# The mixing stage's instruction order on VectorE and GpSimd

### What is the reference?

```python
def _mlstm_head(q, k, v, ig, fg, eps=1e-06):
    ...
    d = jnp.exp(log_d - m)
    c = q @ (k.T / jnp.sqrt(dh)) * d
    n = jnp.maximum(jnp.sum(c, axis=-1, keepdims=True), jnp.exp(-m))
    return c / (n + eps) @ v
...
var = jnp.mean(jnp.square(h.astype(jnp.float32)), axis=-1, keepdims=True)
h = (h * jax.lax.rsqrt(var + 1e-06)).astype(h.dtype) * (1.0 + rms_scale)
...
x = x + _L0_xattn_ref(_layernorm(x, axis=-1), ctx_1024, ctx_1024, ...)
x = x + _L0_ffn_ref(_layernorm(x, axis=-1), ...)
```

### Which lines change?

Three lists are reordered; no operation is added or removed. On GpSimd, `root` of batch t-1 comes before `scale_bias` of batch t-2. On ScalarE, `decays(1)` comes before `normalise`. On VectorE, `weigh(2)` and the second moment come first, with the older batch's `residual` just before the last operation of the second moment, then `stats`, `low_part`, `moments`, and `weigh(3)` last.

```diff
@@ GpSimd, mix_step
                     pool.tensor_tensor(y2, y1[:], rms[:], ALU.mult).then_inc(y2_p, 1)
-                    scale_bias(var3_v, t - 2, mv3, ve3[:], rs3[:], nb3[:], xn3_a, rs3_p)
                 if mid:
                     root(var4_v, t - 1, v4[:], rms_eps[:], ve4[:], rs4[:], rs4_p)
+                if tail:
+                    scale_bias(var3_v, t - 2, mv3, ve3[:], rs3[:], nb3[:], xn3_a, rs3_p)
@@ ScalarE, mix_step
                 if front:
                     decays(0)
+                if front:
+                    decays(1)
                 if last:
                     normalise(t - 3, rs3, nb3, xn3, rs3_p, xn3_a)
-                if front:
-                    decays(1)
@@ VectorE, mix_step
                 if between:
                     between()
-                if tail:
-                    residual(t - 2)
                 if front:
                     weigh(2)
-                if tail:
-                    stats(t - 2, bn3)
-                    own.wait()
                 if mid:
                     dve.wait_ge(ht_mm, t)
                     ...
                     tt(n4[:], sums, rowT[rows_of(t)][:, 1, :, bass.ds((t - 1) * NH, NH)], ALU.max).then_inc(n4_v, 1)
-                    if tail:
-                        moments(bn3, mv3, var3_v)
                     dve.wait_ge(n4_v, t)
                     ...
                     own.step(dve.tensor_reduce(s4[:].rearrange("p n h -> p (n h)"), sq, AX_X, ALU.add))
+                if tail:
+                    residual(t - 2)
+                if mid:
                     dve.scalar_tensor_tensor(out=v4[:], in0=s4[:], scalar=1.0 / HD, in1=r4s[:],
                                              op0=ALU.mult, op1=ALU.mult).then_inc(var4_v, 1)
-                if front:
-                    weigh(3)
+                if tail:
+                    stats(t - 2, bn3)
+                    own.wait()
                 if last:
                     low_part(t - 3)
+                if tail:
+                    moments(bn3, mv3, var3_v)
+                if front:
+                    weigh(3)
```

More of the change, by code:

```diff
@@ L814, in mix_step @@
                     own.step(dve.tensor_reduce(s4[:].rearrange("p n h -> p (n h)"), sq, AX_X, ALU.add))
+                if tail:
+                    residual(t - 2)
+                if mid:
                     dve.scalar_tensor_tensor(out=v4[:], in0=s4[:], scalar=1.0 / HD, in1=r4s[:],
                                              op0=ALU.mult, op1=ALU.mult).then_inc(var4_v, 1)
+                if tail:
+                    stats(t - 2, bn3)
+                    own.wait()
+                if last:
+                    low_part(t - 3)
+                if tail:
+                    moments(bn3, mv3, var3_v)
                 if front:
                     weigh(3)
-                if last:
-                    low_part(t - 3)
             mix_step(0, 0, mid=False, tail=False, last=False)
```

### What did one profiled run look like?

How to read it: one execution, slowest core, us unless ns; L and a number is a source line. 1 busy time by engine, 2 the same in 40 slices (tenths; PEclk the granted TensorE clock), 3 DMA queues, 4 the chain that set the end, 5 groups by cost and what they waited for, 6 DMA issues and landing times.

```text
span 310.5 us, 6381 instructions
## 1 busy us (share of the span) xinstructions
PE 272.5 (88%) x2035; PEld 227.4 (73%) x2042; DVE 216.1 (70%) x564; ACT 159.0 (51%) x323; POOL 102.4 (33%) x169
## 2 busy tenths in 40 slices
PE   0779999999999999559879988887999999999992
PEld 0567879797887967347657877666978888888882
DVE  2794988879798891963397777765398566475654
ACT  2373867768586756614954767574322222322220
POOL 4211122131413050501034545563001544545453
PEclk9999999999999999857997999999799999999997
DMA  7990000000000000000011111000000001010101
GB/s 230 359 363 20 1 3 0 0 0 0 0 1 0 0 2 0 0 2 13 22 37 31 38 35 34 0 2 2 0 1 0 2 0 37 0 34 0 34 0 34
DMA packets 11170, 10.38 MB, mean 33 GB/s; under 512 B 1296, under 2 KB 9872, under 8 KB 11024
## 3 DMA queue, kind: packets, MB, share of 16 engines
q1 hardware_dynamic: 10720, 9.75, 9.9%
q10 hardware_dynamic: 432, 0.39, 0.5%
HBM read 9.09 MB, written 1.05 MB: 33 GB/s over the span
## 4 chain that ended last, share of the span: by engine, by line
PE 48%; DVE 22%; issue 11%; POOL 8%; ACT 6%; DMA 2%; SPq 1%; POOLq 0%; DVEq 0%; ACTq 0%
PE ps L1218 14%; PE ps L1225 9%; PE ps L1109 5%; PE ps L1036 4%; PE ps L1083 4%; POOL rs L286 3%; DVE s_max L623 3%; DMA x_res<-in_x 2%; DVE g_sub L624 2%; DVE g_max L623 2%; POOL rs L296 2%; PE ps L1260 2%; ACT g_exp L397 2%; DVE s_work L624 1%; DVE g_sub L842 1%
## 5 line engine op out<-in xcount | busy, mean ns | idle before, releaser
L553 ACT ACTIVATE g_sub<-ps 128x512 f32<-128x512 f32 x40 | 23.9, 597 | 59.4 <-PE ps L1218 59.3
L358 POOL TENSOR_TENSOR g_exp<-g_exp 128x512 f32<-128x512 f32 x27 | 34.4, 1275 | 56.7 <-DVE g_exp L928 56.7
L842 DVE TENSOR_TENSOR g_sub<-ps,g_sub 128x512 f32<-128x512 f32 x40 | 27.5, 688 | 26.1 <-ACT g_sub L553 25.7
L1225 PEld LDWEIGHTS ps<-we_d_s,g_sub 128*128 128x128 f32 x320 | 41.1, 191 | 5.6 <-issue 1.2
L1225 PE MATMUL ps<-we_d_s,g_sub 128*128 128x128 f32 x320 | 42.6, 276 | 1.0 <-DVE g_sub L842 1.0
L410 ACT ACTIVATE xn<-x_res,nb,rs 128x128 f32 (+1 forms) x48 | 20.5, 485 | 23.8 <-POOL nb L297 23.8
L294 POOL TENSOR_TENSOR nb<-mv,minus 128x2 f32<-128x2 f32 x24 | 5.1, 214 | 72.5 <-DVE mv L586 72.5
L1139 PE MATMUL ps<-qT,kTm 128*128 128x256 f32 (+1 forms) x64 | 23.4, 451 | 3.8 <-DVE eT L785 2.4
L928 DVE TENSOR_TENSOR g_exp<-ps,ctxT_s 128x512 f32<-128x512 f32 x32 | 21.8, 682 | 1.4 <-PE ps L1225 0.7
L451 ACT COPY eT<-ps 128x1024 f32<-128x1024 f32 x16 | 16.4, 1027 | 10.7 <-PE ps L1083 10.6
L303 POOL TENSOR_TENSOR xn_lo<-xnT,xn_hi 128x256 fp32r<-128x256 f32 x8 | 5.8, 729 | 46.8 <-ACT xnT L404 46.8
(11 more groups left out here) (212 smaller groups left out, 692.9 us busy)
## 6 DMA issues: line engine op xcount, KB each, us to landing
ctxT_s<-in_ctxT SPq DMA_DIRECT2D x1, 1024.0 KB, 8.9
kTm<-in_ctxT SPq DMA_DIRECT2D x32, 32.0 KB, 1.8
vv<-in_ctx SPq DMA_DIRECT2D x8, 128.0 KB, 2.2
out<-x_res SPq DMA_DIRECT2D x4, 256.0 KB, 2.3
x_res<-in_x SPq DMA_DIRECT2D x1, 896.0 KB, 7.4
we_g_s<-in_we_g SPq DMA_DIRECT2D x1, 640.0 KB, 6.4
we_u_s<-in_we_u SPq DMA_DIRECT2D x1, 640.0 KB, 7.5
we_d_s<-in_we_d SPq DMA_DIRECT2D x1, 640.0 KB, 9.3
```

What stands on the lines that cost most here:

```text
L358: pool.tensor_tensor(acc[:], acc[:] if e > 1 else yw[0][:], yw[e % 2][:], ALU.add).then_inc(acc_p, 1)
L553: act.activation(si[par][:], halves(ps0, par), ACT.Silu).then_inc(si_a, 1)
L842: tt(hh[par][:], halves(ps1, par), si[par][:], ALU.mult).then_inc(hh_v, 1)
L1225: ins = mm(ps[:, m * P:(m + 1) * P], hh[e % 2][:, m * P:(m + 1) * P], we_d[:, e, :], start=(m == 0 and not add), stop=True, skip_group_che ...
```

### How fast was the old version?

| what | value |
|---|---|
| timed runs | 309.38, 311.18, 313.21 us (median 311.18) |
| the profiled execution: span | 310.5 us |
| TensorE matmul busy | 272.5 us, 88% of the span |
| VectorE busy | 216.1 us, 70% |
| ScalarE busy | 159.0 us, 51% |
| GpSimd busy | 102.4 us, 33% |

### Did it help?

Change in run time: +2.0%.

With the change the kernel took 317.84 us (median of 4 runs, 317.48 to 318.26) against 311.32 us before (4 runs, 309.38 to 313.21): a ratio of 1.0197, 95% interval 1.0155 to 1.0240. That is +6.1 us by the ratio, +6.5 by the medians. The profiled execution took 317.75 us, with a span of 315.9 us; the span before was 310.5, so the traces have +5.4 us to explain. The mean granted clock of TensorE was lower in the trace before (0.961) than in the trace after (0.973), which makes +5.4 a low reading.

The account below looks back on a forecast made before the run. The prediction took TensorE's ring, lengthened by the later last-head weighting, as the only bound: five full steps +3.5 to +4.5 us, step 2 about 0.3, last step roughly nil, total about +4.5, so 315.5 us, range 309.5 to 319.5.

Parts of the forecast that it names:

- the path that was summed: TensorE's ring in the mixing stage, from last head's weighting through value matmuls, copies, decays: about 7.9 us instead of 7.2.
- alone sets the pace: Mixing step: TensorE's ring gets longer by +0.7 us and is the only one to set the step; GpSimd's ring gets shorter.
- by 0.1 to 0.2 us on top of its sum: ScalarE's copies in a mixing step: the layer norm's later end may hold them up some 0.1 to 0.2 us more.
- the earlier root and the later layer norm of the older batch roughly cancel: Last step, on GpSimd: gain on the root and loss on the layer norm roughly cancel, so nothing was added.
- five full steps: Full steps of the mixing stage: together +3.5 to +4.5 us, from +0.7 us each and a possible 0.1 to 0.2 more.
- step 2: Mixing step that has no low part: adds about 0.3 us (0.65 − 0.35).
- The rival that was named: GpSimd's ring really alone: 0.7 us or more of layer norm leaves each of six steps, about 306 us; faster by over 2%, 0.08.

### Why was the prediction right on the time and only half right on the cause?

**The main cause of the outcome.** The reorder made the kernel about 6 us slower (317.84 us against 311.32, ratio 1.0197) because two results that other engines wait for moved back in in-order lists. One is the last head's weighting on VectorE, which TensorE needs before the next scores and the value matmuls. The other is the older batch's layer norm on GpSimd, for which ScalarE's normalise waits, with the copies of the value matmuls behind it. In the traces the four later full steps cost 2.9 us of the 5.4, and the last step with the hand-over to the experts 3.0. With normalise alone moved behind the copies (and, after the mixing, behind one silu) the kernel took 313.81 instead of 317.84 us; with the last weighting alone put back directly behind the second moment 317.92, no gain; with both 309.94, 0.6% less than before (interval 0.4 to 0.8).

**Right: the price of the path that was summed.** The prediction followed TensorE's closed path: from the last weighting through value matmuls, copies and decays back to VectorE and the next last weighting. It was said that the residual with its wait (0.65 us) and the low part (0.41) move ahead of the last weighting, less 0.35 us of slack: 7.9 us a step instead of 7.2. With normalise out of the way of ScalarE's copies, so that this path runs by itself, a full step took 7.85 us. In the change as made it was 7.98, and TensorE's wait for that weighting grew from 0.83 to 1.52 us. It was also right to leave statistics and moments out of the sum: they stood ahead of the last weighting before as well.

**Wrong: that this path "alone sets the pace".** The other barrier is as high, and in the change as made it is even the later one: the copies started 0.30 us after the value matmuls had ended, right behind normalise, against 0.14 us before; and with the last weighting put back the step stayed at 7.98 us, while the copies started 3.71 us after the weighting instead of 2.70. The prediction did see the layer norm hold up ScalarE's copies, by 0.1 to 0.2 us on top of its sum. Measured from the end of the weighting they started 2.70 us later (191.51 − 188.81) instead of 2.55 (190.43 − 187.88), so 0.15 is right as long as the weighting is late itself. But it was read as a small addition to the first path, and it is the visible end of a second one: with GpSimd's and ScalarE's new order on VectorE's old one the step was 8.04 us and the time 317.69. That two paths of 7.85 and 7.98 us lie so close is luck for the forecast: the sum over the one came near the step that the other set.

**Wrong: that in the last step "the earlier root and the later layer norm of the older batch roughly cancel".** They don't: the last step and the hand-over took 23.35 us instead of 20.39, 3.0 of the 5.4, at nearly the same granted clock (0.93 and 0.92). The sum set GpSimd's gain on the root against its loss on the layer norm, as if the layer norm's only reader were far off. Its reader is the next thing in ScalarE's list, and in that step the table load, a silu and the copies queue up behind it (4.11 us of standing still, where it was 1.54). Moving only ScalarE's normalise and silu took away 3.58 us there, of which up to 1.7 can be a higher clock in that trace. The Trainium skill's page "PSUM — Partial Sum Buffer", section "Engine vs sequencer instructions", says that the queues of ScalarE, VectorE and GpSimd are strict first in, first out. The traces agree: ScalarE stood for 4.11 us in front of a normalise while a silu behind it needed nothing of what it waited for, and reached that silu earlier (203.88 instead of 208.73) only when the list was changed.

**Not settled: the first of the full steps.** The forecast had five full steps at +0.7 us or a little more, and +0.3 for step 2. Steps 4 to 7 cost 2.9 us together, as forecast. Steps 2 and 3 changed by 0.02 us (17.17 against 17.15), but TensorE's granted clock was 0.90 there before and 1.00 after, and its matmuls took 14.71 and 13.53 us; the forecast of about 1 us may be hidden under that difference.

**The total.** The forecast was +4.5 us, all of it in the steps, and 0 at the end; the medians moved by 6.5 us, and the traces show +2.9 in steps 4 to 7 and +3.0 at the end. The time of 317.84 us lies in the range of 309.5 to 319.5 although a term of 3.0 us was put at nothing, because the range reaches 4 us above the forecast of 315.5. Whether within 2% (chance 0.7) or slower by over 2% (0.22) came in, the runs don't decide: the interval of the ratio is 1.0155 to 1.0240.

**The rival that was named** was that GpSimd's path really is alone in setting the pace, with some 306 us. It isn't: with the root first and nothing changed on VectorE, the step rose to 8.04 us. But it held a grain of truth. Once both barriers were out of the way the new order was worth something: 7.09 us for a step, against 7.2.

### What carries over to other kernels?

When an operation moves back in an in-order list, look up who reads its result and what stands behind that reader in the reader's own list: the price is paid there, and most of all in the last pass of a pipeline, where other work queues up behind the same wait. When one fix gives nothing, look for a second barrier of the same height before giving up the theory: here one edit gave 0 us, the other 4.0, and both 7.9. A price worked out for the steady step should be added up with the first and the last steps on a line of their own.

### What did the runs show of the hardware that was not expected?

At the hand-over TensorE's granted clock can fall for some microseconds, at a different place in each of these two traces. The view by stretches shows it (stretch, its length, then busy us and instructions of TensorE, its weight loads, VectorE, ScalarE and GpSimd, then the granted clock as a share of 2.4 GHz). Before, in the routing's matmuls:

```profile
217.20:222.60 5.40, 5.40 (x33) 5.40 (x34) 0.40 (x1) 1.25 (x1) 0.00 (x0) 0.68 0.00 0
```

after, in the shared experts' matmuls, behind a stretch in which TensorE worked 3.17 of 5.76 us:

```profile
211.34:217.10 5.76, 3.17 (x22) 2.69 (x21) 3.15 (x12) 2.00 (x5) 3.72 (x7) 0.96 0.00 0
217.10:219.90 2.80, 2.80 (x9) 2.23 (x8) 2.36 (x7) 0.70 (x3) 0.20 (x2) 0.50 0.00 0
...
224.20:228.00 3.80, 3.76 (x33) 3.76 (x34) 0.42 (x1) 1.28 (x1) 0.00 (x0) 1.00 0.00 0
```

A granted clock of 0.50 is the 1.2 GHz level, 1.00 the 2.4 GHz level. The routing's matmuls took 5.40 us before and 3.80 after, while the experts' matmuls in the slow stretch took 0.63 us each instead of about 0.40. Over the whole hand-over the clock was 0.92 before (202.29 to 222.68) and 0.93 after (204.74 to 228.09), so the clock is not where the 3.0 us went. Reading only the routing's matmuls would have shown a gain of 1.6 us that the change did not make. Nor is the place a mark of the kernel: 13 executions of the kernel before, on one chip, had mean granted clocks from 0.961 to 0.979 and took 309.54 to 312.78 us. So a difference of a microsecond between two single traces is read only beside the clock of the stretch. The Trainium skill's page "TensorE: Matmul & The Clock Gate", in its Part 1, says that the clock goes by how busy TensorE has been recently. The slow stretch behind the half-idle one agrees with that; but in the run with GpSimd's and ScalarE's new order alone the clock was 1.00 over a hand-over in which TensorE worked 16.61 of 23.65 us, so this case does not show when it falls.
